# Layer 0's time weights laid out on 128 partitions, and their product moved ahead of the last feed-forward products

**Trace summary.** One profiled execution on the slowest core, in us unless ns is written; L12 is line 12 of the kernel. 1 busy time (PEld: TensorE's weight loads), 2 busy tenths in 40 slices (PEclk: granted clock), 3 DMA queues, 4 the chain that ended last, 5 costly groups with the idle time before them and its releaser, 6 DMA issues.

```text
span 2342.8 us, 23434 instructions; the slowest of 8 cores (2332.2 to 2342.8 us)
## 1 busy us (share of the span) xinstructions
PE 1661.7 (71%) x7445; PEld 652.0 (28%) x7445; DVE 1367.7 (58%) x1795; ACT 1250.6 (53%) x1441; POOL 173.2 (7%) x244
## 2 busy tenths in 40 slices
PE   0066456767656655569999986986579888777786
PEld 0022122222222221234444432332453333211222
DVE  8788589998989888533331036145665444233354
ACT  1474288888888787401111133123345666787773
POOL 1000032233100000000000000000120000000000
PEclk9987777667877876879999999998559999887898
DMA  6443301111133211763310031011121010201022
GB/s 162 114 102 59 58 14 27 21 21 20 30 57 61 45 30 36 193 111 64 65 35 27 1 51 22 1 19 18 29 49 23 14 18 10 46 18 37 28 99 99
DMA packets 103696, 113.23 MB, mean 48 GB/s; under 512 B 80148, under 2 KB 80564, under 8 KB 101496
## 3 DMA queue, kind: packets, MB, share of 16 engines
q1 hardware_dynamic: 91192, 71.05, 11.6%
q0 software_dynamic: 12384, 40.69, 10.7%
HBM read 115.96 MB, written 16.81 MB: 57 GB/s over the span
## 4 chain that ended last, share of the span: by engine, by line
PE 39%; ACT 22%; DVE 21%; issue 15%; DMA 2%; DVEq 0%; SPq 0%; ACTq 0%; POOL 0%; POOLq 0%
PE PS L1385 9%; PE PS L1426 5%; DVE cs L929 3%; PE PS L1927 3%; PE PS L1889 3%; PE PS L1603 3%; ACT wgu L1902 2%; PE PS L1981 2%; ACT pt L1902 2%; PE PS L1036 2%; DVE rt L1519 2%; PE PS L1795 2%; PE PS L793 2%; ACT frac L881 2%; ACT sqr L1530 1%
## 5 line engine op out<-in xcount | busy, mean ns | idle before, releaser
L1385 PE MATMUL PS<-xn_fm,wgu 128*128 128x512 bf16 x1024 | 224.6, 383 | 14.5 <-DVE bdh L1367 14.5
L959 PE MATMUL PS<-sq,bones 128*128 128x512 bf16 x256 | 97.0, 520 | 122.4 <-ACT sq L942 122.4
L1902 ACT ACTIVATE pt<-PS,negb 128x1024 bf16<-128x1024 f32 (+2 forms) x128 | 122.1, 986 | 55.2 <-PE PS L1889 38.7
L1902 ACT ACTIVATE wgu<-PS,negb 128x1024 bf16<-128x1024 f32 (+2 forms) x128 | 122.5, 990 | 52.1 <-PE PS L1889 41.2
L1395 ACT ACTIVATE rl<-PS 128x1024 bf16<-128x1024 f32 x32 | 32.8, 1025 | 218.5 <-PE PS L1385 206.7
L929 DVE TENSOR_TENSOR_SCAN cs<-vr,carr 128x1024 bf16<-128x1024 bf16 x64 | 147.6, 2338 | 0.0
L793 PE MATMUL PS<-xn_fm,wz 128*128 128x512 bf16 x512 | 126.6, 404 | 28.5 <-SPq L111 26.3
L929 DVE TENSOR_TENSOR_SCAN cs<-vr 128x1024 bf16<-128x1024 bf16 x64 | 143.7, 2278 | 0.0
L1385 PEld LDWEIGHTS PS<-xn_fm,wgu 128*128 128x128 bf16 x1024 | 100.8, 99 | 137.9 <-issue 19.4
L1795 PE MATMUL PS<-RQ,wgu 128*128 128x512 bf16 x512 | 130.1, 400 | 11.4 <-DVE RV L1770 8.0
L942 ACT ACTIVATE sq<-cs 128x1024 bf16<-128x1024 bf16 x128 | 127.8, 1047 | 5.7 <-DVE cs L929 4.9
(11 more groups left out here) (303 smaller groups left out, 3243.3 us busy)
## 6 DMA issues: line engine op xcount, KB each, us to landing
wz<-l_wz POOLq DMA_DIRECT2D x32, 384.0 KB, 5.1
xt<-x SPq DMA_DIRECT2D x8, 1024.0 KB, 6.8
wgu<-l_wgu POOLq DMA_DIRECT2D x8, 1024.0 KB, 11.3
wgu<-l_wproj POOLq DMA_DIRECT2D x32, 256.0 KB, 3.5
RQ<-x SPq DMA_DIRECT2D x16, 512.0 KB, 4.0
out<-RQ SPq DMA_DIRECT2D x16, 512.0 KB, 2.9
xres<-x SPq DMA_DIRECT2D x10, 512.0 KB, 5.7
x<-sgt SPq DMA_DIRECT2D x10, 512.0 KB, 2.6
```

The costliest lines, as they stand in the source:

```text
L959: t = do("tensor", lambda e, _s=s2, _r=r: e.matmul(PM[:, _s * 512:(_s + 1) * 512], bones[:], sq[_r][k][:, _s * 512:(_s + 1) * 512], start= ...
L1385: g = (lambda e, _w=w, _f=f, _d=dc, _b=bb, _t=tt: e.matmul(PS[:, _b + _f * 512:_b + (_f + 1) * 512], _w[:, _d * 512 + _f * 128:_d * 512 + ...
L1902: e.activation(pt[_g][:, 0:_o], PS[:, _b:_b + _o], AF.Exp, bias=sb["negb2"][:, _h:_h + 1], scale=0.125))
```

**Starting point.**

| what | value |
|---|---|
| time, median of 3 runs | 2341.93 us (2338.61 to 2342.72) |
| profiled execution's own time | 2344.3 us |
| its span, slowest of 8 cores | 2342.8 us (cores 2332.2 to 2342.8) |
| PE busy | 1661.7 us (71%) |
| DVE busy | 1367.7 us (58%) |
| ACT busy | 1250.6 us (53%) |
| POOL busy | 173.2 us (7%) |

**Computes.**

```python
xn = _layernorm(x, axis=-1)
# attention of layer 0 (K = 32 heads, L = 2048 tokens)
z = x @ W_in                                  # 2 * 1024 + 32 columns
z = conv over tokens, 4 taps, one filter per column, + b_conv
s_raw = z[..., 2 * D:].reshape(B, L, K, 1)
time_w = exp(-softplus(decay) * (L - 1 - pos))  # 28 heads
         exp(-softplus(anchor) * pos)           # 4 heads
p = jnp.exp(jnp.clip(score_scale * s_raw, -20.0, 20.0))
p_w = (p * time_w)[..., None]
cs = jnp.cumsum([p_w * re_m, p_w * im_m, p_w], axis=1)
num_re, num_im, den = jnp.split(cs, 3, axis=-1)
inv_den = 1.0 / jnp.maximum(den, 0.0001)
...
# feed-forward of layer 0: x and weight are quantized in blocks of 32
g = _silu(einsum('bsd,od->bso', x_q, w_q) + bias)
x = x + s * g
```

**Change tried.**

- The 32 columns of the time weights are put on 128 partitions: partition 32j + r holds column r for tokens 512j to 512j + 511. The product's stationary operand is widened with zeros to 224 columns for each of the 8 input chunks, and a window of 128 of them selects the partition group. 32 matmuls of 512 tokens add up in one PSUM bank, and 24 of 3 tokens bring the convolution's halo. The operand's load grows from 64 KB to 448 KB in the kernel's type.
- The product is queued on TensorE before the products of the last two token pairs, not between them.
- The elementwise instructions work on 128x512 instead of 32x2048. The running sum restarts in each group; a 128x128 matmul with a column of group ends gives what the earlier groups add.
- The results are brought to the old layout by 12 transfers from SyncE, and the barrier does not wait for them; the matmuls that read them do.
- The set-up of the derivative weights, of thd and of wyb, which stood behind the loop, stands behind the first weight pair's quantization, and its exponentials ahead of the loop.

```diff
--- before.py
+++ after.py
@@ -104,9 +104,11 @@
             lambda E, _f=f, _s=slot: _f(E[eng]).then_inc(E["S"][_s], 16))
         return (slot, self.counts[slot])
-    def barrier(self, name="ph"):
+    def barrier(self, name="ph", but=()):
+        but = [t[0] for t in but]
         for s in ["te", "act", "dve", "gp"] + self.slots:
-            if self.cnt(s):
+            if self.cnt(s) and s not in but:
                 self.need("sync", (s, self.cnt(s)))
         v = self.op("sync", lambda e: e.nop(), name)
@@ -171,7 +173,13 @@
     tw = np.zeros((32, T), np.float32)
     tw[:28] = -dist[None, :]
     tw[28:] = -pos[None, :]
-    c["c_negtime"] = tw
+    c["c_negtime"] = np.ascontiguousarray(
+        tw.reshape(32, 4, 512).transpose(1, 0, 2).reshape(128, 512))
+    low = np.zeros((4, 32, 4, 32), np.float32)
+    for r in range(32):
+        for j in range(4):
+            low[:j, r, j, r] = 1
+    c["c_low"] = low.reshape(128, 128)
     kex = np.zeros((64, 8, 128), BF16NP)
     for cc in range(8):
...
@@ -216,9 +224,9 @@
         for tap in range(4):
             wz[fc, r, 1024 + tap * 128 + r] = wc[tap, fc * 128:(fc + 1) * 128]
     h["l0_wz"] = wz
-    h["l0_wsr"] = np.ascontiguousarray(
-        W_in[:, 2048:2080].reshape(8, 128, 32).transpose(1, 0, 2)
-        .reshape(128, 256))
+    wsr = np.zeros((128, 8, 224), np.float32)
+    wsr[:, :, 96:128] = W_in[:, 2048:2080].reshape(8, 128, 32).transpose(1, 0, 2)
+    h["l0_wsr"] = wsr.reshape(128, 8 * 224)
@@ -286,7 +294,7 @@
         kb.S(nm, shape, dt)
     mark = kb.marker()
     emit_l0_ffn(kb)
-    kb.barrier()
+    kb.barrier(but=kb.t_pw + kb.t_d2)
     kb.free_to(mark)
     emit_l0_attn(kb)
...
-    svec = kb.S("svec", (32, 8), F32)
-    srw = kb.S("srw", (128, 256), BF16)
...
+    low = tmpw[:, 0:128]
...
+    need("scalar", small["l0_slopes"], small["l0_deriv"])
+    t_dv = do("scalar", lambda e: e.activation(dv3[:, 0:3], dv3[:, 0:3], AF.Exp,
+                                            bias=0.0, scale=1.0))
+    t2 = do("scalar", lambda e: e.activation(svec[:, 7:8], svec[:, 5:6], AF.Exp,
+                                             bias=0.0, scale=1.0))
+    need("scalar", t2)
+    t_sp = do("scalar", lambda e: e.activation(svec[:, 7:8], svec[:, 7:8], AF.Ln,
+                                               bias=1.0, scale=1.0))
...
         t_wq += t_xq[b]
+        if n > 0:
+            continue
+        need("vector", t_dv)
+        t = do("vector", lambda e: e.tensor_reduce(dv3[:, 3:4], dv3[:, 0:3], AX.X,
+                                                   ALU.add))
+        need("vector", t)
+        t = do("vector", lambda e: e.reciprocal(dv3[:, 3:4], dv3[:, 3:4]))
+        need("vector", t)
+        t = do("vector", lambda e: e.tensor_scalar(
+            out=dv3[:, 0:3], in0=dv3[:, 0:3], scalar1=dv3[:, 3:4], scalar2=None,
+            op0=ALU.mult))
+        need("tensor", t)
+        t_dvp = do("tensor", lambda e: e.matmul(PS[:, 3584:3587], ones1[:],
+                                                dv3[:, 0:3], start=True, stop=True))
+        need("vector", t_dvp)
+        t = do("vector", lambda e: e.tensor_copy(sb["dv128"][:, 0:3],
+                                                 PS[:, 3584:3587]))
+        need("vector", t)
+        do("vector", lambda e: e.tensor_scalar(
+            out=sb["dv128"][:, 3:4], in0=sb["dv128"][:, 2:3], scalar1=-1.0,
+            scalar2=None, op0=ALU.mult))
+        need("vector", small["l0_theta_r"], small["l0_wy"], small["l0_ns"])
+        do("vector", lambda e: e.tensor_scalar(
+            out=sb["thd"][:], in0=sb["thd"][:], scalar1=float(1.0 / (2 * np.pi)),
+            scalar2=None, op0=ALU.mult))
+        for j in range(8):
+            do("vector", lambda e, _j=j: e.tensor_scalar(
+                out=sb["wyb"][:, _j * 128:(_j + 1) * 128],
+                in0=wy_f[:, _j * 128:(_j + 1) * 128], scalar1=nsr[:, _j:_j + 1],
+                scalar2=None, op0=ALU.mult))
+    need("gpsimd", t_facw)
+    t_low = dma("gpsimd", "s_low", lambda e: e.dma_start(
+        out=low, in_=H["c_low"][:, :]))
     need("vector", t_fac)
...
+    def project_time():
+        need("tensor", t_srw, *t_xnt[0], *t_xnt[1])
+        for k, (o, q0, w) in enumerate(((2048, 0, 512), (2560, -3, 3))):
+            for j in range(k, 4):
+                for dc in range(8):
+                    f = (lambda e, _o=o, _w=w, _d=dc, _j=j, _q=j * 512 + q0, _k=k:
+                         e.matmul(
+                             PS[:, _o:_o + _w],
+                             srw[:, _d * 224 + 96 - 32 * _j:_d * 224 + 224 - 32 * _j],
+                             xn_fm[:, _d * T + _q:_d * T + _q + _w],
+                             start=(_j == _k and _d == 0), stop=(_j == 3 and _d == 7)))
+                    t = do("tensor", f) if (j, dc) == (3, 7) else kb.op("tensor", f)
+        return t
     for p in range(2):
         stats(p)
@@ -615,82 +683,34 @@
         if p + 1 < NP:
             normalize(p + 1)
         quantize(p)
+        if p == NP - 1:
+            t_z = project_time()
         if p >= 1:
             ffn(p - 1)
-    sr_z = qa[0:32, 0:T + 3]
-    sr_c = xnf[0][0:32, :]
-    negt = xt[0][0:32, :]
-    sr_d = xt[1][0:32, :]
+    WT = 512
+    sr_z = qa[:, 0:WT + 3]
+    sr_c = xnf[0][:, 0:WT]
+    negt = xt[0][:, 0:WT]
+    sr_d = xt[1][:, 0:WT]
+    pw_r, dh, dl = (sb["wgu0"][:, 2048 + k * WT:2048 + (k + 1) * WT] for k in range(3))
     need("sync", kb.t_xt_last)
     t_neg = dma("sync", "s_xt0", lambda e: e.dma_start(
         out=negt, in_=H["c_negtime"][:, :]))
-    need("scalar", small["l0_slopes"], small["l0_deriv"])
-    t = do("scalar", lambda e: e.activation(dv3[:, 0:3], dv3[:, 0:3], AF.Exp,
-                                            bias=0.0, scale=1.0))
-    t2 = do("scalar", lambda e: e.activation(svec[:, 7:8], svec[:, 5:6], AF.Exp,
-                                             bias=0.0, scale=1.0))
-    need("scalar", t2)
-    t_sp = do("scalar", lambda e: e.activation(svec[:, 7:8], svec[:, 7:8], AF.Ln,
-                                               bias=1.0, scale=1.0))
-    need("vector", t)
-    t = do("vector", lambda e: e.tensor_reduce(dv3[:, 3:4], dv3[:, 0:3], AX.X,
-                                               ALU.add))
-    need("vector", t)
-    t = do("vector", lambda e: e.reciprocal(dv3[:, 3:4], dv3[:, 3:4]))
-    need("vector", t)
-    t = do("vector", lambda e: e.tensor_scalar(
-        out=dv3[:, 0:3], in0=dv3[:, 0:3], scalar1=dv3[:, 3:4], scalar2=None,
-        op0=ALU.mult))
-    need("tensor", t)
-    t_dvp = do("tensor", lambda e: e.matmul(PS[:, 3584:3587], ones1[:],
-                                            dv3[:, 0:3], start=True, stop=True))
-    need("vector", t_dvp)
-    t = do("vector", lambda e: e.tensor_copy(sb["dv128"][:, 0:3],
-                                             PS[:, 3584:3587]))
-    need("vector", t)
-    do("vector", lambda e: e.tensor_scalar(
-        out=sb["dv128"][:, 3:4], in0=sb["dv128"][:, 2:3], scalar1=-1.0,
-        scalar2=None, op0=ALU.mult))
-    need("vector", small["l0_theta_r"], small["l0_wy"], small["l0_ns"])
-    do("vector", lambda e: e.tensor_scalar(
-        out=sb["thd"][:], in0=sb["thd"][:], scalar1=float(1.0 / (2 * np.pi)),
-        scalar2=None, op0=ALU.mult))
-    for j in range(8):
-        do("vector", lambda e, _j=j: e.tensor_scalar(
-            out=sb["wyb"][:, _j * 128:(_j + 1) * 128],
-            in0=wy_f[:, _j * 128:(_j + 1) * 128], scalar1=nsr[:, _j:_j + 1],
-            scalar2=None, op0=ALU.mult))
-    need("tensor", t_srw, *t_xnt[0], *t_xnt[1])
-    t_z = [None] * 4
-    for s in range(4):
-        for dc in range(8):
-            f = (lambda e, _s=s, _d=dc: e.matmul(
-                PS[0:32, 2048 + _s * 512:2560 + _s * 512],
-                srw[:, _d * 32:(_d + 1) * 32],
-                xn_fm[:, _d * T + _s * 512:_d * T + _s * 512 + 512],
-                start=(_d == 0), stop=(_d == 7)))
-            if s == 3 and dc == 0:
-                need("tensor", t)
-            if dc == 7:
-                t_z[s] = do("tensor", f)
-            else:
-                kb.op("tensor", f)
     ffn(NP - 1)
-    do("vector", lambda e: e.memset(qa[0:32, 0:3], 0.0))
-    need("vector", t_z[3])
-    t = do("vector", lambda e: e.tensor_copy(qa[0:32, 3:T + 3],
-                                             PS[0:32, 2048:4096]))
+    need("vector", t_z)
+    do("vector", lambda e: e.tensor_copy(qa[:, 0:3], PS[:, 2560:2563]))
+    t = do("vector", lambda e: e.tensor_copy(qa[:, 3:WT + 3], PS[:, 2048:2048 + WT]))
     need("vector", t, small["l0_wconv_sr"], small["l0_bconv_sr"],
          small["l0_score"])
     t = do("vector", lambda e: e.tensor_scalar(
-        out=sr_c, in0=sr_z[:, 0:T], scalar1=svec[:, 0:1], scalar2=None,
+        out=sr_c, in0=sr_z[:, 0:WT], scalar1=svec[:, 0:1], scalar2=None,
         op0=ALU.mult))
     for tap in range(1, 4):
         need("vector", t)
         t = do("vector", lambda e, _t=tap: e.scalar_tensor_tensor(
```

(48 more changed lines are left out.)

**After the run.** The kernel needs nearly the same time, 0.38% less.

| | before | after |
|---|---|---|
| time, median of 8 runs | 2343.22 us | 2334.01 us |
| ratio, with its 95% interval | | 0.9962 (0.9949 to 0.9974) |
| profiled execution, its own time | 2344.3 us | 2338.58 us |
| its span, slowest core | 2342.8 us | 2337.0 us |
| middle core of the eight | 2335.1 us | 2325.8 us |

The change makes the kernel 8.9 us faster (2343.22 x 0.0038), with 6 to 12 as the interval; 19 were forecast. The middle core is the median of the eight cores' spans in the profiled execution. A few executions, in which the cores of one die had a lower granted clock, are left out of the ratio.

A forecast was written before the change was run, and what follows sets the result against it. The prediction took VectorE's time weights' chain before the attention to bound the kernel. An attention start 22 us earlier, less 3.5 for the set-up, gave about 19 and an expected 2323.0 us, range 2317.0 to 2331.0.

The forecast's parts named there:

- the one named: Time weights' chain on VectorE before the attention: TensorE idles 26.28 us, so what leaves this chain leaves the kernel.
- The sizes forecast for the instructions: Time weights on VectorE: three convolution taps fall from 7.23 to about 2 us, the scan from 4.40 to about 1.2.
- The set-up's price: Between weight pairs, where VectorE has no idle time: some 13 short instructions and a wait on TensorE, estimated 3.5 us.
- The floor of the feed-forward products: Last feed-forward products become the new floor; their last Silu ends near 236.5 us, and ScalarE's exponential comes only after it.
- The reason given for the 9 us: Last Silu moves from 245.57 to near 236.5 us because the time weights' product leaves from between the last feed-forward products.
- The way from the last Silu to the attention: VectorE ends at 243, SyncE's twelve transfers at 0.54 each near 246.5, release adds 1.9: attention near 248.5 us.
- The prediction's sum, 22 less 3.5: Attention starts 22 us earlier, less 3.5 for the set-up between weight pairs: net about 19.
- The attention behind starts with the same work, so it should keep this: Kernel from the attention on: stays bound as it was, so the net gain of about 19 us should be kept.
- The stated risk: Second weight pair: late operand and small loads stall VectorE by more than 20 us, kernel about 2348; chance of slower 0.02.

**Why the prediction was wrong, and where it was right.**

The kernel became 8.9 us faster (6 to 12), and the forecast was 19. The main cause of the gain is the one named: the time weights' chain, 32x2048 instructions that ran alone at the end of the feed-forward part, became 128x512 instructions, most of which fit behind the last pair's products, so the attention's first matmul started 15.8 us earlier (269.8 to 254.0 us on the middle core). From the last Silu to the attention it now takes 13.3 us and not 25.1, and the last Silu ends 15.1 us behind the last quantization and not 22.3. No run has the old layout with the rest of the change, so how the layout and the set-up's move share the gain is read from these parts alone. The sizes forecast for the instructions held: taps 2.48 us where about 2 was said, scan 1.23 for 1.2. The 15.8 us alone would have brought the time to about 2326 us, within the stated range of 2317 to 2331; that the kernel behind the start keeps the gain is what failed.

**The set-up's price was right.** It was put at 3.5 us of VectorE in a stretch without idle time, and took 3.7 (26.24 to 29.94 us). With the set-up alone moved back behind the loop the last quantization ended 3.3 us earlier than in the changed kernel and the attention started 4.6 earlier (the rest is TensorE's clock, see the next point), and the kernel took 0.9932 of the time before, where the changed one takes 0.9962. So it is a real cost, and a needless one.

**The floor of the feed-forward products was set too low, by TensorE's clock.** The prediction let the last Silu end 9 us earlier, 13.3 us behind the last quantization and not 22.3. On the two cores where TensorE kept the full rate it came at 13.5, so the floor itself was well placed. But the prediction left out that TensorE, with the product gone from between the last two pairs, idles until the last pair's transposed operand arrives: 2.8 us on the traced core, behind which the granted clock was 0.56 of full for 7 us, near the lower of the two levels, 1.2 and 2.4 GHz. Eighteen matmuls took 7.2 us where the next eighteen took 4.3. The middle core's Silu ended 15.1 us behind the quantization. With twelve unused matmuls in the gap the clock stayed at 1.00, the Silu came at 13.5 to 13.6 on every core, and the attention started 2.2 us earlier. The Trainium skill, "TensorE: Matmul & The Clock Gate", "What's actually happening", says that a gate passes half the pulses or all of them by how busy the engine has been of late. The trace agrees, with 3.60 us for eight matmuls behind the gap and 1.90 for eight later ones.

**The reason given for the 9 us was mostly another one.** The prediction credited them to the product's new place. With the product put back between the last two pairs the last Silu still ended 16.1 us behind the quantization, and the attention started at the same time as in the changed kernel, 254.0 us. So of the 7.2 us gained there the place brought about 1. The other 6.2 came with the rest of the change, and the rows show where: before, the set-up's small matmul stood in TensorE's queue ahead of the product, TensorE waited 3.70 us for it, and the product then took 8.75 us; with the set-up gone from there it started 5.2 us earlier against the quantization and took 7.65. The prediction booked the set-up's move as a cost only.

**The way from the last Silu to the attention was 1.3 us too short.** It was put at 12.0 us and took 13.3. VectorE's short instructions and waits took 7.1 where 6.5 was said, and the twelve transfers took about 0.6 us each on SyncE's queue and not 0.54. With the clock's 1.8 this makes the 3 us or so missing at the start. (The prediction's sum, 22 less 3.5, is 18.5; it was rounded up to 19.)

**"The attention behind starts with the same work, so it should keep this" was the failed step.** It had two faults. First, the stretch from the last scan to the last product with wout takes 48.1 us and not 46.3, on every core. It does so too when the changed kernel is held back until the attention starts at the old time (then the kernel takes 1.0011 of the time before, 0.9994 to 1.0027), and it does not when the old kernel is made to start its attention 10.3 us earlier by leaving work out. So it is not the earlier start. The change has two table loads fewer on ScalarE, so every later ScalarE instruction stands two places earlier in its stream; one of them, which begins the sums over the last stored rows, then starts 0.28 us later, TensorE idles 9.77 us and not 9.49, and its slow stretch grows. With two 128x1 instructions added, all of it was gone: 9.49 and 46.3. That the place matters is shown. It goes with the loading of instructions: in the three kernels with the old count (before, with work left out, with the two instructions added) an 8 KB packet of the instruction queue starts 5.5 to 5.8 us ahead of the late instruction, and in the five with the new count it starts behind it. What in the loading costs the 0.28 us stays open.

Second, from there to the end the middle core took 1359.8 us and not 1357.4. About half of this has the same cause. In layer 1 another ScalarE instruction is late by about as much (idle 4.05 to 4.08 us and not 3.78, on every core), and the way to the last rotated key takes 651.6 us and not 650.4; with the two instructions added it is 3.78 and 650.4 again. The remaining 1 us or so no run isolates: single cores differ by 10 us there with the granted clock (the slowest had 0.833 over its whole span, the others 0.843 or more).

By the runs, then, on the middle core: forecast 19; less 3.2 at the start; less 1.8 behind the last scan; less 1.2 in layer 1; less about 1.2 further on, not explained. That leaves 11.6. The middle core did gain 11.2, from 2335.6 us (median of 19 executions of the kernel before) to 2324.4 (seven of the changed one). The time is that of the slowest core, which lay 4.6 us above the middle one before, 7.1 in the seven executions of the changed kernel, and 4 to 6 in its five variants. These 2.5 us bring 11.2 near the 8.9. They look like scatter of seven executions, since the variants do not have them, but no run tests it.

**The stated risk** of a stall of over 20 us at the second weight pair did not come: VectorE waited 0.82 us there, for TensorE's small matmul.

**What to carry to other kernels.**

When work leaves the place in front of a product, ask when that product's operand arrives: an engine that idles there may lose in clock much of what the move saved. Look at the whole queue in front of the instruction that is to start earlier: here a set-up matmul that waited for VectorE held back more than the product did that was moved. Independent set-up belongs where the bounding engine waits, not where it is full: some 3.5 us at either place, but all but free at one. A change of a few us shows in a multi-engine kernel beside side effects of its size, so compare stage by stage, on all cores, and test a stage that shifted on every core alike by a kernel that shares only the suspected trait.

**What the runs showed of the hardware.**

- Two instructions more or fewer on ScalarE, near 240 us, moved the start of another one, near 925 us, by 0.28 us, on eight of eight cores and in each kernel looked at (9.2 us behind the last scan with the old count, 9.5 with the new). Three more instructions are late by as much with the new count (idle 2.16 and not 1.88 us near 833, 4.07 and not 3.78 near 1387, and, with one core of the kernel before as an exception, 0.96 and not 0.68 to 0.75 near 1724). In the records of ScalarE the four stand 127, 256 and 256 apart, and the packets of the instruction queue are 8 KB.
- A TensorE idle time of 9.77 and not 9.49 us was followed by slow matmuls for 6.3 and not 3.0 us, on all eight cores of the changed kernel and of the one before. With the set-up moved back the idle time was 10.12 us, and the stretch was as long, 48.2. In the gap before the last pair the idle time did not decide: on the changed kernel's core 1 it was 2.98 us and the pair ran at full rate (eight matmuls in 1.90), while on core 7 it was 2.76 and they took 3.60.

```profile
227.50 0.37 PE L644 MATMUL PS<-fbh,ones 64*128 64x512 bf16 x1 [2.98 <-DMA xq_t<-xq_st]
227.80 1.90 PE L648 MATMUL PS<-wqT,xq_t 128*128 128x512 bf16 x8
```

- A small transfer cost its issuing queue no less than a large one: eight of 32 KB took 4.85 us on SyncE, 0.6 each, and one of 512 KB (xres) 0.35. They stand in front of the barrier although it does not wait for their landing.
- ScalarE's table load took 1.28 us each time. The Trainium skill, "ScalarE: Activation LUTs", "What ACT_TABLE_LOAD costs", has about 1283 ns for every set, and the trace agrees.
